# Four feed-forward stages put into one block on a fixed SBUF map

### What is the reference?

```python
def act_qdq(x):                      # 16 bits, one scale for the whole tensor
    scale = jnp.maximum(jnp.max(jnp.abs(x)) / 32767, 1e-12)
    return jnp.clip(jnp.round(x / scale), -32768, 32767) * scale

def ffn(x, w_gate, w_up, w_down):    # weights 1536 x 512, 1536 x 512, 512 x 1536
    x = act_qdq(x)
    up = act_qdq(x @ lpbq_dequant(w_up).T)       # 4-bit blocks of 32
    gate = act_qdq(x @ lpbq_dequant(w_gate).T)
    sig = fixed_qdq_u16(sigmoid(gate))           # round(sig * 65536) / 65536
    gate = act_qdq(gate * sig)
    o = act_qdq(gate * up)
    return o @ lpbq_dequant(w_down).T

x = x + attention(layernorm(x), ctx, ctx)
x = x + ffn(layernorm(x), w_gate, w_up, w_down)
```

### Which lines change?

The four stages become one block. All buffers lie at fixed offsets of one SBUF map, and stages that follow one another use the same bytes. PSUM is one tensor of 8 banks. Loops over pairs of tiles are written out. The up projection takes the tiles in the order of `UP_TILES`, the last two being still in SBUF, so `u_raw` is stored in that order. The prepared down weights go to DRAM during the gate stage and come back during the peak, since their place is used in between. The rounded sigmoids of the last eight gate chunks are kept. The second gate pass is one VectorE instruction (gate x scale x sigmoid, rounded) in place of a product on VectorE and a scaling on ScalarE; for 12 chunks ScalarE rounds the sigmoid. In the peak, five of the 32 chunks are done on VectorE alone, and the sizes of eight are made earlier. Two of the up chunks are taken from where they were staged, without a load. The first down chunk goes in three pieces.

```diff
+UP_TILES = (7, 6, 0, 1, 2, 3, 4, 5)
+PEAK_CHUNKS = (*range(8), 30, 31, *range(8, 30))
+LOADED = tuple(k for k in range(N) if PEAK_CHUNKS[k] < N - 2)
+U_BUFS, UQ_BUFS, FQ_BUFS = 5, 3, 4
+W_DOWN_AT = (-6, -3, 1)
+SIZE_ON_ACT = tuple(g for g in range(N) if g * 9 % 16 < 9)
+KEPT = tuple(range(N - 8, N))
+GATE_OF_PEAK = tuple(UP_TILES[n // CH] * CH + n % CH for n in PEAK_CHUNKS)
+SECOND = (*KEPT, *(g for g in GATE_OF_PEAK if g not in KEPT))
+SIGQ_ON_ACT = tuple(k for k in range(len(KEPT), N) if k % 2 == 0)
+PEAK_PRE = tuple(k for k in range(N) if GATE_OF_PEAK[k] in KEPT)
+PEAK_ON_DVE = (10, 14, 19, 24, 29)
+PEAK_ON_ACT = tuple(k for k in range(N) if k not in PEAK_ON_DVE)
+PEAK_SIZES = tuple(k for k in PEAK_ON_ACT if k not in PEAK_PRE)
+FIRST_STEPS = 18
+def passes_of(m):
+    return min(m * N // FIRST_STEPS, N), max(m - FIRST_STEPS, 0) * N // (N - FIRST_STEPS)
...
+                def load_u(l):                                             # SyncE
+
+                    n = PEAK_CHUNKS[LOADED[l]] if l < len(LOADED) else l - len(LOADED)
+                    free = l - U_BUFS
+                    if l < 2:
+                        sp.wait_ge(s_gq, N)
+                    elif l < U_BUFS - 1:
+                        sp.wait_ge(s_full, 2 * T * IC)
+                    elif l < U_BUFS:
+                        sp.wait_ge(s_fq, N)
...
+                        sp.wait_ge(s_uq, PEAK_ON_ACT.index(LOADED[free]) + 1)
+                    sp.wait_ge(s_st[n % 2], 16 * (N // 2 + n // 2 + 1))
+                    sp.dma_start(u[l % U_BUFS][:], u_raw[n // CH, n % CH]).then_inc(s_u[l % U_BUFS], 16)
+
+                def load_w_down(third):
+                    sp.wait_ge(s_otop, max(PEAK_PRE) + 1)
+                    sp.wait_ge(s_wd, 16 * IC // 2)
+                    which = slice(third * C, (third + 1) * C)
+                    sp.dma_start(w_next[:, IC:2 * IC][:, which], w_down_out[:, which]).then_inc(s_wdin, 16)
...
+                for m in range(N):                                         # ScalarE, up
+                    evacuate(N + m)
+                    (first, second), (first_end, second_end) = passes_of(m), passes_of(m + 1)
+                    for g in range(first, first_end):
+                        first_pass(g)
+                    for k in range(second, second_end):
+                        if k >= len(KEPT):
+                            second_pass(k)
+                        if len(KEPT) <= k - 2 < 2 * len(KEPT):
+                            size_of_kept(k - 2 - len(KEPT))
...
+                def second_pass(k):                                        # VectorE
...
+                    ints = kept_at(g)
+                    if k in SIGQ_ON_ACT:
+                        x = SIGQ_ON_ACT.index(k)
+                        dve.wait_ge(s_sigx, x + 1)
+                        ints = sigx[x % 2][:]
...
+                    chunk = gq[:, g // CH, g % CH]
+                    dve.scalar_tensor_tensor(chunk, chunk, sc.col(F_INV), ints, ALU.mult, ALU.mult).then_inc(s_fq, 1)
...
+                def product_peak(k):
...
+                        dve.tensor_tensor_reduce(prod[k % 2][:], size_of, uq[a % UQ_BUFS][:], 1.0, 0.0,
+                                                 ALU.mult, ALU.max, accum_out=peak_o[:, k:k + 1]).then_inc(s_otop, 1)
+                        return
...
+                    dve.tensor_scalar(uqd[:], u[l % U_BUFS][:], sc.col(U_INV), None, ALU.mult).then_inc(s_uqd, 1)
+                    dve.wait_ge(s_uqd, d + 1)
+                    dve.tensor_tensor(prod[k % 2][:], gq[:, g // CH, g % CH], uqd[:], ALU.mult).then_inc(s_prod, 1)
+                    dve.wait_ge(s_prod, d + 1)
+                    dve.tensor_reduce(peak_o[:, k:k + 1], prod[k % 2][:], AXX, ALU.max,
+                                      apply_absolute_value=True).then_inc(s_otop, 1)
...
+        ffn_stage(nc, wf, wf_parts, xn2T, x_int, g_raw, u_raw, w_down, x1, out, peak_x)
```

More of the change, by code:

```diff
@@ L920, in sem @@
         def sem(n):
[L921 to L929, removed]
@@ new lines, in ffn_stage @@
+        stage = [at(160 + 6 * k, f"stage{k}", [P, PIECES, S], F32) for k in range(2)]
+        raw = [at(172 + 6 * k, f"raw{k}", [P, CW], F32) for k in range(2)]
+        sig = [at(184 + 6 * k, f"sig{k}", [P, CW], F32) for k in range(2)]
+        size = [at(196 + 3 * k, f"size{k}", [P, CW], I16) for k in range(2)]
+        sigq = at(202, "sigq", [P, CW], U16)
+        keep = at(120, "keep", [P, len(KEPT), CW], U16)
+        u = [at(kb, f"u{k}", [P, CW], F32) for k, kb in enumerate((172, 178, 144, 150, 184))]
@@ L950, in gate_stage, with parts_done @@
+        s_oi, s_ohi, s_olo, s_pass, s_dfull, s_y = (sem(n) for n in ("oi", "ohi", "olo", "pass", "dfull", "y"))
+        s_r = [sem(f"r{k}") for k in range(2)]
+        s_out = [sem(f"out{k}") for k in range(2)]
+        G_SET, F_SET, U_SET = 1, 2, 3
+        X_READY, G_READY, F_READY, U_READY, O_READY = 1, 2, 3, 4, 5
+        def parts_done(n):
+            return n + PIECES if n >= 0 else 0
         with nc.Block() as block:
@@ L971, in _ @@
                                  wf_parts[pieces].rearrange("k p a n -> p k (a n)")).then_inc(s_w[c], 16)
[L972 to L996, removed]
@@ L998, in _ @@
-                store_parts(0, 0)
-                tiles_in_pairs(sp, [ints, lo, evac, wq], growth, turn)
+                load_xn(1)
+                for q in range(3):
+                    load_weights(q)
+                store_x(0)
+                for n in range(N):
+                    t, c = n // CH, n % CH
+                    store_chunk(n, g_raw[t, c])
+                    if c == 0 and t + 2 < T:
+                        load_xn(t + 2)
+                    if c == 1 and t + 1 < T - 2:
+                        store_x(t + 1)
+                    for q in range(3, IC):
+                        if n == W_AT[q - 2]:
+                            load_weights(q)
+                    for q in range(IC // 2, IC):
+                        if n == min(W_DONE[q] + 1, N - 1):
+                            sp.wait_ge(s_wlo, 2 * (q + 1))
+                            sp.dma_start(w_down_out[:, 2 * q - IC:2 * q - IC + 2], w_next[:, 2 * q:2 * q + 2]).then_inc(s_wd, 16)
+                    if n >= N - 2:
+                        load_gate(n - (N - 2))
@@ new lines, in load_w_down @@
+                def load_w_down(third):
[4 more added lines that the diff above has]
+                for m in range(N):
+                    i, c = m // CH, m % CH
+                    store_chunk(N + m, u_raw[i, c])
+                    if c == 0 and 2 <= i + 1 < T:
+                        sp.wait_ge(s_full, T * IC + i * IC)
+                        sp.wait_ge(s_xst, 16 * (UP_TILES[i + 1] + 1))
+                        sp.dma_start(xp[i % 2][:], x_int[UP_TILES[i + 1]]).then_inc(s_x[i % 2], 16)
+                    for g in range(passes_of(m)[0], passes_of(m + 1)[0]):
+                        if g + 2 < N:
+                            load_gate(g + 2)
+                    if m == N - 3:
+                        load_u(0)
+                        load_u(1)
@@ L1029, in weights_high @@
                     for k in range(2):
-                        act.activation(w_next[:, t * 3 + (2 * j + k), 0].rearrange("p c n -> p (c n)"), wbank[:, k],
+                        act.activation(w_next[:, 2 * q + k, 0].rearrange("p c n -> p (c n)"), wbank[:, k],
                                        ACT.Copy, scale=W_UP).then_inc(s_whi, 1)
[L1033 to L1048, removed]
@@ L1050, in _, with evacuate @@
-                high(0)
-                tiles_in_pairs(act, [ints, full, *xst, *st, tops, wt], growth, turn)
+                def evacuate(n):
+                    if n >= 2:
+                        act.wait_ge(s_st[n % 2], 16 * (n // 2))
+                        act.wait_ge(s_top, n - 1)
+                    for j in range(PIECES):
+                        r = n * PIECES + j
+                        act.wait_ge(s_full, r + 1)
+                        act.activation(stage[n % 2][:, j], bank[:, r % RING], ACT.Copy).then_inc(s_evac, 1)
@@ new lines, in size_of_kept @@
+                def size_of_kept(k):
+                    act.wait_ge(s_fq, k + 1)
+                    act.activation(keep[:, k].bitcast(I16), gq[:, KEPT[k] // CH, KEPT[k] % CH], ACT.Abs).then_inc(s_pre, 1)
+                for m in range(N):
+                    evacuate(N + m)
[7 more added lines that the diff above has]
+                            size_of_kept(k - 2 - len(KEPT))
@@ new lines, in peak_size, with staged_or_loaded @@
+                def peak_size(a):
+                    g = GATE_OF_PEAK[PEAK_SIZES[a]]
+                    if a >= FQ_BUFS:
+                        act.wait_ge(s_otop, PEAK_SIZES[a - FQ_BUFS] + 1)
+                    act.wait_ge(s_fq, SECOND.index(g) + 1)
+                    act.activation(fq[a % FQ_BUFS][:], gq[:, g // CH, g % CH], ACT.Abs).then_inc(s_abs, 1)
+                def staged_or_loaded(k):
+                    if k < N and PEAK_CHUNKS[k] >= N - 2:
```

(171 more changed lines are left out.)

692 lines of the change are left out of this document (244 added, 448 removed).

### What does the profiler show before the change?

How to read it: one execution, slowest core, us unless ns; L and a number is a source line. 1 busy time by engine, 2 the same in 40 slices (tenths; PEclk the granted TensorE clock), 3 DMA queues, 4 the chain that set the end, 5 groups by cost and what they waited for, 6 DMA issues and landing times. The chain is left out here.

```text
span 1780.5 us, 25088 instructions
## 1 busy us (share of the span) xinstructions
PE 1502.4 (84%) x9104; PEld 718.7 (40%) x9104; DVE 1277.7 (72%) x2350; ACT 960.8 (54%) x1220; POOL 214.2 (12%) x287
## 2 busy tenths in 40 slices
PE   1389999999999999974999999899899100899997
PEld 1234545454545454431444444344344000344443
DVE  7497999999999989863454554599999755534433
ACT  2245556565655555551232332699899898524322
POOL 0232132232322323121000000000000000000000
PEclk9999999999999999996899999899999655899999
DMA  5332223232323222224555452688522476445443
GB/s 187 138 102 64 74 72 114 78 114 82 111 84 108 84 84 60 85 90 160 206 188 197 164 195 97 235 295 311 214 112 113 150 258 236 145 157 193 141 171 113
DMA packets 99087, 257.35 MB, mean 145 GB/s; under 512 B 13344, under 2 KB 38176, under 8 KB 95392
## 3 DMA queue, kind: packets, MB, share of 16 engines
q1 hardware_dynamic: 98976, 255.91, 42.0%
HBM read 143.40 MB, written 87.03 MB: 129 GB/s over the span
## 5 line engine op out<-in xcount | busy, mean ns | idle before, releaser
L1573 PE MATMUL d_bank<-w_up_down,d_op 128*128 128x512 f16 x1152 | 250.8, 381 | 133.7 <-DVE d_op L1533 133.7
L877 PE MATMUL u_bank<-u_xp,w_up_down 128*128 128x512 f16 x1152 | 254.5, 384 | 20.3 <-ACT u_stage L1248 11.8
L877 PE MATMUL g_bank<-g_xp,g_w 128*128 128x512 f16 x1152 | 253.5, 382 | 20.2 <-DVE g_xp L1071 20.2
L675 DVE CUSTOM_DVE_ANT_0 a_sc<-a_sc,a_causal 128x512 f32<-128x512 f32 (+3 forms) x512 | 239.6, 514 | 40.0 <-PE a_sc L782 38.4
L599 ACT ACTIVATE a_pt<-a_sct 128x512 f32<-128x512 f32 x320 | 179.9, 592 | 111.3 <-PE a_sct L806 110.6
L1573 PEld LDWEIGHTS d_bank<-w_up_down,d_op 128*128 128x128 f16 x1152 | 113.1, 98 | 271.5 <-DVE d_op L1533 134.2
L877 PEld LDWEIGHTS u_bank<-u_xp,w_up_down 128*128 128x128 f16 x1152 | 113.2, 99 | 161.4 <-ACT u_stage L1248 14.9
L877 PEld LDWEIGHTS g_bank<-g_xp,g_w 128*128 128x128 f16 x1152 | 113.4, 98 | 155.9 <-issue 24.4
L1046 ACT ACTIVATE g_stage<-g_bank 128x512 f32<-128x512 f32 x96 | 56.5, 597 | 157.8 <-PE g_bank L877 157.8
L532 POOL TENSOR_TENSOR a_rot<-a_rot,a_sin 128x512 f32<-128x512 f32 x64 | 91.2, 1432 | 361.8 <-DVE a_rot L653 361.8
L1115 DVE TENSOR_REDUCE g_top<-g_stage 128x1 f32<-128x1536 f32 x32 | 56.1, 1753 | 109.4 <-ACT g_stage L1046 109.4
(11 more groups left out here) (157 smaller groups left out, 2373.4 us busy)
## 6 DMA issues: line engine op xcount, KB each, us to landing
scratch_g_raw<-g_stage SPq DMA_DIRECT2D x32, 768.0 KB, 3.3
u_raw<-scratch_g_raw SPq DMA_DIRECT2D x32, 768.0 KB, 4.6
scratch_u_raw<-u_stage SPq DMA_DIRECT2D x32, 768.0 KB, 3.5
p_raw<-scratch_u_raw SPq DMA_DIRECT2D x32, 768.0 KB, 4.3
d_raw<-scratch_u_raw SPq DMA_DIRECT2D x32, 768.0 KB, 4.3
a_ks<-a_qkp SPq DMA_DIRECT2D x192, 64.0 KB, 2.0
a_qs<-a_qkp SPq DMA_DIRECT2D x192, 64.0 KB, 2.0
a_xt<-in_x SPq DMA_DIRECT2D x8, 1024.0 KB, 5.7
```

The lines of the kernel that those rows point to most:

```text
L675: last = dve.tensor_tensor_reduce(bank[:, col:col + w], bank[:, col:col + w], causal[:, S - w:], 1.0, LOWEST, ALU.add, ALU.max, accum_out= ...
L877: last = pe.matmul(bank, left(a, c), right(z, c), start=n == 0, stop=n == 3 * chunks - 1)
L1573: last = pe.matmul(banks[st][:].rearrange("p (r n) -> p r n", r=C), op[:, c, a, j, cols], w[:, rows_of, z, ic % C, :], start=(c, j, a, z) ...
```

### What were the times without the change?

| what | value |
|---|---|
| time, median of 3 | 1784.84 us (1783.12 to 1785.39) |
| the profiled execution | 1782.36 us, span 1780.5 us, mean granted clock 0.94 |
| busy, TensorE / VectorE / ScalarE | 1502.4 / 1277.7 / 960.8 us |
| products of gate / up / down | 253.5 / 254.5 / 250.8 us, 1152 matmuls each |
| eviction of up (L1248) | 587 ns, three to a chunk |
| ScalarE on a chunk: raw gate to integers (L1253) / sigmoid (L1234) / size (L1259) / second integers (L1239) | 1572 / 1573 / 1484 / 1575 ns |
| VectorE on a chunk: sigmoid to integers (L1299) / product (L1306) / product with maximum (L1303 and its read) / maximum alone (L1282, L1310) | 956 / 1759 / 1758 + 83 / 1750 ns |
| VectorE, integers of the down product (L1525) | 1819 ns |
| load of one chunk of u, 768 KB | 4.3 us from issue to landing |

### What happened to the run time?

The edit saved 3.4% of the run time.

| | before | after |
|---|---|---|
| median of 4 runs | 1785.12 us | 1723.76 us (1720.91 to 1725.21) |
| ratio | | 0.9657, 95% interval 0.9641 to 0.9672 |
| the profiled execution | 1782.36 us, span 1780.5 us | 1725.05 us, span 1723.0 us |
| busy, TensorE / VectorE / ScalarE | 1502.4 / 1277.7 / 960.8 us | 1499.1 / 1266.0 / 904.8 us |

The account below looks back on a forecast made before the run. The prediction took the feed-forward part's chain of whole-tensor maxima, on which TensorE waits, to set the end. From 1784.8 us it took 39 (gap) and 14 (up stage): about 1732 us, range 1714 to 1754.

Parts of the forecast that it names:

- The gap: TensorE's wait between up and down products: 133.7 us before, forecast to become 95 us, 39 us less.
- the 80: Peak stage's part of the gap: taken as 80 us, beside engine work of 70 us on ScalarE and 72 on VectorE.
- The idea behind it: Peak stage: ScalarE's 97 us for 32 chunks falls to 70 us, with VectorE at 72 us.
- The step that the second gate pass ends with the up products: Up stage: with ScalarE at about 252 us and VectorE about 239, within TensorE's 254, the second pass ends with the products.
- The step that the loads of u become nearly as long as the work: Peak stage: 28 chunks of u and two thirds of the down weights, 24 MB, take 71 us before latencies.
- the forecast's own sum: DMA engines: 236 GB/s took 0.69 of them, so about 340 GB/s is their top.
- This term: Up stage and the wait ahead of it: 14 us saved, from the first-tile wait and fewer eviction waits.
- The wait for the first tile: Ahead of the up products: TensorE's 8.5 us wait for the first x tile goes.
- The terms that it names: Up stage: ScalarE sheds eight sigmoids and 32 second scalings, takes on 12 roundings and eight sizes, 281 to about 252 us.
- The strongest way to be slower: Loads of u at 4.3 us each leave the gap; straight-line code and evictions delay TensorE 2%: about 1795 us, slower's chance 0.03.

Follow-up runs that it names:

- all four undone: Changed kernel with peak sizes and scalings all on ScalarE, two-step second pass, first up tile stored and reloaded, down stage's u loads after the peak: 1768.60 us, ratio 0.9920.

### Why was the prediction right?

The main cause: between the up products and the down products, and within the up stage, TensorE waited for ScalarE and VectorE, and the change made ScalarE's share of that work smaller and put it earlier. TensorE's gap between up and down fell from 133.7 to 95.0 us, and the up stage together with the wait ahead of it from 274.8 to 254.2 us. The largest single part is the second gate pass in one VectorE instruction: with the pass put back to two steps (a product on VectorE, a scaling on ScalarE) and its roundings on VectorE, the changed kernel lost 30.6 us; with the roundings alone put back, 5.9 us; so some 25 us hang on ScalarE's 32 scalings and the hand-offs of this form of two steps. Relieving ScalarE in the peak, the stage that looks for the maximum of gate times up, was worth 10.3 us, the first up tile used where it lies 9.8 us, and loading the down stage's first chunks during the peak 5.3 us. With all four undone 46.9 us came back, against a sum of 56.0: in the gap the parts add up (28.1 one by one, 28.7 together), in the up stage they hide one another (26.2 one by one, 15.3 together). The last 14 us stay with the rest of the change, the kept sigmoids, the order of the work, the buffers and the single block among it, and no run tells those apart.

**The gap.** Forecast was 95 us: 10 until the first scaling of u, 80 of peak, 5 until the first down product. The trace has 8.4, 82.5 and 4.1 us, 95.0 in all. That the sum is met to the tenth is luck: the parts miss by 1.6, 2.5 and 0.9 us and cancel, and the 80 were 72 us of work with 8 us on top that no working stood behind. In the trace the 82.5 us are 3.5 us of gate work that VectorE still has to do, 10.2 us in which VectorE waits for scalings, and about 69 us of its work on the products. The idea behind it, that the limit passes from ScalarE's 97 us to about 72 us on both engines, holds: with all of the preparation put back on ScalarE it was busy for 88 of 88 us. The step that the second gate pass ends with the up products did not hold: it ended 12.0 us behind the last of them, and VectorE's share in the last three gate chunks is what the sum of the peak's work leaves out. VectorE's first product starts 8.6 us after u's maximum is reduced, and because of that the relief brought 10 us and not the 14.5 that 97 against 82.5 us suggests.

**The loads.** The step that the loads of u become nearly as long as the work was right on length and not on their being a limit near 340 GB/s. Over the 88 us of the peak the DMA engines moved 324 GB/s at 0.85 of their time, which by the forecast's own sum would put the top at 381 GB/s, and one fortieth of the span reached 364 GB/s. No wait of ScalarE or VectorE in the peak ended on a load: five buffers, each refilled as soon as it was read, were enough, though a load of u took 6.2 us from issue to landing (the median of 62, those for the down stage among them) and not 4.3.

**The up stage.** This term was mis-sized: 14 us were forecast and 20.6 measured. The wait for the first tile was right (8.5 us). Of the 11.8 us of eviction waits 6 were to stay, and 4.5 did, 7.3 us saved. Left out was TensorE's clock. In the kernel before, the up products were busy for 254.5 us, in the changed kernel for 249.7. Before, the products behind both long waits ran slowly at first: from 1119 to 1125 us, right behind the wait of 8.46 us for the first tile, the granted clock was 0.52, about 1.2 of 2.4 GHz, and in the 6 us behind a wait of 5.85 us for an eviction it was 0.59 on average. First the stretch behind the first tile (us, the engines' busy times, then the granted clock, the DMA share and GB/s), then the products behind the 5.85 us and, for comparison, as many behind a wait of 1.5 us in the kernel with all four parts undone:

```profile
1119.00:1125.00 6.00, 5.08 (x13) 1.88 (x14) 0.00 (x0) 0.00 (x0) 0.00 (x0) 0.52 0.67 279
```

```profile
1293.95 49.21 PE L877 MATMUL u_bank<-u_xp,w_up_down 128*128 128x512 f16 x216 [5.85 <-ACT u_stage L1248]
```

```profile
1293.56 46.79 PE L895 MATMUL f_bank<-f_xp,f_w_up_down 128*128 128x512 f16 x216 [1.50 <-ACT f_stage L1164]
```

The 216 products took 2.4 us more, and the 684 behind the first wait 2.3 us more than 93.40 us for 432 would make (an estimate from the changed kernel's timeline). The changed kernel goes from gate to up without a stop, has no wait for an eviction above 1.1 us, and its granted clock is 1.00 over the up stage. 8.5 + 7.3 + 4.8 = 20.6 us. The Trainium skill, "TensorE: Matmul & The Clock Gate", section "HAM oscillation — how this bites in real kernels", describes a kernel in which the wait for a load between two groups of products brings the clock down to half, so that each next group begins slow. By that account such a wait costs more than its length, and the traces agree for the long waits: with the first tile loaded again TensorE waited 7.4 us and its next 504 products took 111.6 us instead of 108.9. Waits of 1.0 to 1.1 us cost nothing more in the traces.

**ScalarE's prices.** The forecast put 252 us of work on ScalarE in the up stage, inside TensorE's time, from durations of the kernel before, and the evictions were hardly waited for (4.5 us). The terms that it names make 249 us; two further sizes, which the changed kernel makes in its first gate pass, make it 252, with 1.57 us for each of the 12 roundings. ScalarE itself waited 23.1 us for TensorE's products and 4.1 us for VectorE in that stage, and its work ran past the last product though it is less than TensorE's time. The 12 roundings were a little cheaper than 1.57 us. They scale by a constant and took 1.483 us, and a scaling by a column of SBUF 1.559 to 1.575 us. The Trainium skill, "ScalarE: Activation LUTs", section "What ACT_TABLE_LOAD costs", states a fixed part plus 0.833 ns per element, and 93 ns more for each operand that is a pointer to a column. By that rule the two forms differ by 93 ns, and the traces agree roughly, with 76 to 92 ns.

**The strongest way to be slower.** Named was a gap as long as before, because the loads of u follow one another at 4.3 us each, and TensorE held up by 2% of its 760 us, for about 1795 us; its own terms make 1800 us, or 1791 with the 8.5 us that go in any case. The loads were not taken one after another at their landing time (no engine waited for one in the peak), and written-out code did not hold TensorE up: its 1152 up products followed one another with only 4.5 us of waits, and gate, up and down products took 754.1 us in all against 758.8 before.

**The total.** 39 + 14 = 53 us were forecast. The medians moved by 61.4 us, the two profiled spans by 57.5; the two differ because the profiled execution before was 2.8 us below its median and the one after 1.3 us above. The 57.5 us are 38.7 in the gap and 20.6 in the up stage, less 2.1 us by which the first gate product came later and some tenths elsewhere: all of the miss that the traces show lies in the up stage's term.

### What carries over to other kernels?

Where a stage needs a whole tensor's maximum before the next may begin, add up each engine's work on both sides of that point: what one engine can do earlier or another can take over comes off the gap, until the next engine's left-over work from the stage before is the limit. Undo parts one at a time and then together: here the parts summed to 56 us and gave 47 together, and the traces showed in which stage they overlap. And count a long wait of TensorE as its length plus the slow products behind it: here waits of 4.7 to 8.5 us cost 1.7 to 2.9 us on top, those of about 1 us nothing.

### What did the runs show of the hardware?

A long wait of TensorE in the middle of a stream cost more than itself. With the second gate pass put back to two steps, 36 products took 9.63 us instead of 7.94 us behind a wait of 2.11 us and again behind one of 4.72 us (TensorE's timeline: start, duration, and the wait ahead in brackets):

```profile
1314.07 7.94 PE L895 MATMUL f_bank<-f_xp,f_w_up_down 128*128 128x512 f16 x36 [0.26 <-ACT f_stage L1158]
1324.12 9.63 PE L895 MATMUL f_bank<-f_xp,f_w_up_down 128*128 128x512 f16 x36 [2.11 <-ACT f_stage L1158]
1338.47 9.63 PE L895 MATMUL f_bank<-f_xp,f_w_up_down 128*128 128x512 f16 x36 [4.72 <-ACT f_stage L1158]
...
1374.15 7.94 PE L895 MATMUL f_bank<-f_xp,f_w_up_down 128*128 128x512 f16 x36 [2.06 <-ACT f_stage L1158]
```

The granted clock was 0.91 from 1312 to 1350 us and 1.00 in the 12 us before and the 24 us after. Waits of 1.0 to 1.1 us in the changed kernel left the next 36 products at 7.94 us. Around 2 us it went both ways: with the two steps a later wait of 2.06 us left the next 36 at 7.94 us, and in the kernel before the change 144 products took 31.25 us behind a wait of 2.02 us, as long as behind 1.50 us. The traces do not tell what makes the difference.

The other surprise is that the DMA engines moved 324 GB/s for 88 us, most of it rows of u of 6 KB per partition loaded through one queue into five buffers, without holding up either engine.
